# Expert stage of a small language-model tower: pairs of expert and 128-place block, sums kept in block buffers

## What was changed

The 8192 picked rows, put in the order of the experts, are numbered; a task is a pair of an expert and a block of 128 consecutive places that holds rows of it. There are at most 127 tasks, and the loop runs over 128, as before. A task loads 128 rows from a window of the expert's region that may begin before its first row, where zeros lie, so that its rows stand at their places in the block; VectorE adds its scaled outputs to the block's buffer in SBUF (64 blocks) and its destinations to the block's list. GpSimd waits for the last task of a block and scatters the block: 64 scatters in place of 128, each preceded by two small operations on the list. SyncE fetches each task's first weights (128 KB) from DRAM into one of eight buffers, beside the task's rows; ScalarE's copy falls away, and ScalarE takes both relu halves. The whole of the first weights is no longer loaded at the start; zero fills of the regions' heads and of the block buffers are added there. The table is computed in more steps (block, row and last task of each block).

```diff
-    NT = NE + (N * PICKS - 1) // P
+    NB = N * PICKS // P
+    NT = NB + NE - 1
     RING = 16
-    W_BUFS = 4
+    W_BUFS = 8
...
-        EW = FF + FC + FC * D
-        experts = sb("experts", [P, NE, EW])
+        experts = sb("experts", [P, NE, FC * D])
+        b1_T = sb("b1_T", [P, NE, FC])
+        y_blocks = sb("y_blocks", [P, NB + 1, D])
+        block_rows = sb("block_rows", [P, NB + 1])
+        no_row = sb("no_row", [P, 1])
+        rows_done = sb("rows_done", [P, NB])
+        weighed = sb("weighed", [P, 3, NE])
+        block_rows_i = sb("block_rows_i", [P, NB], U32)
...
-                sp.dma_start(experts[:, g * E:(g + 1) * E, 0:FF], W1[g].rearrange("e d f -> d e f")
-                             ).then_inc(s("experts_in"), 16)
-                sp.dma_start(experts[:, g * E:(g + 1) * E, FF + FC:EW],
+                sp.dma_start(experts[:, g * E:(g + 1) * E, :],
                              W2[g].rearrange("e (p c) d -> p e (c d)", c=FC)).then_inc(s("experts_in"), 16)
 
...
+            for k in range(4):
+                sp.dma_start(x_rows[k * NE // 4 * REGION:(k + 1) * NE // 4 * REGION, :].rearrange(
+                    "(e r) w -> r e w", r=REGION)[0:P], pad_rows[:].unsqueeze(1).broadcast_to([P, NE // 4, ROWLEN])
+                             ).then_inc(s("padded_first"), 16)
+            sp.dma_start(y_blocks[:], pad_rows[:, 0:D].unsqueeze(1).broadcast_to([P, NB + 1, D])
+                         ).then_inc(s("padded_first"), 16)
...
-            def rows_in(it, r):
-                row = sp.snap(row_regs[r], min_val=0, max_val=NE * REGION)
-
-                ge(sp, f"y_stored{r}", it * 16)
+            def rows_in(t, r, lane_):
+                row = sp.snap(row_regs[lane_], min_val=0, max_val=NE * REGION)
+
+                ge(sp, "y_summed", t - RING + 1)
+                ge(sp, "rows_kept", t - RING + 1)
                 sp.dma_start(x_t[:, r, :], x_rows[bass.ds(row, P), :]).then_inc(s(f"tile_loaded{r}"), 16)
 
-
-
-            sp.wait_ge(s("table_ready"), 3)
+            def w1_in(t, r, lane_):
+                e = sp.snap(e_regs[lane_], min_val=0, max_val=NE - 1)
+
+                ge(sp, "h_ps1", t - W_BUFS + 1)
+                sp.dma_start(w_now[:, r % W_BUFS, :], w1_rows[bass.ds(e, 1)].squeeze(0)
+                             ).then_inc(s(f"w1_now{r % W_BUFS}"), 16)
+
+            def task_regs(lo):
+                sp.load(row_regs, tab_r[0:1, lo])
+                sp.load(e_regs, tab_e[0:1, lo])
...
             for k in range(PADS):
-                lo = k * PR % RING
                 if k == 2:
                     sp.wait_ge(s("padded_third"), 16 * PR)
                 if 2 <= k < PADS - 1:
 
                     sp.wait_ge(s(f"padded{k % 2}"), 16 * PR * (k // 2))
-                sp.load(row_regs[lo:lo + PR], tab_r[0:1, k * PR:(k + 1) * PR])
+                task_regs(slice(k * PR, (k + 1) * PR))
                 if k + 3 < PADS:
                     sp.load(pad_regs, pad_at[0:1, (k + 3) * PR:(k + 4) * PR])
                 for r in range(PR):
-                    rows_in(k * PR // RING, lo + r)
+                    t = k * PR + r
+                    rows_in(t, t % RING, r)
+                    w1_in(t, t % RING, r)
                     if k + 3 < PADS:
                         pad(r, f"padded{k % 2}")
             with sp.Fori(NE // RING, NT // RING) as it:
-                sp.load(row_regs, tab_r[0:1, bass.ds(it * RING, RING)])
                 for r in range(RING):
-                    rows_in(it, r)
-
-            for r in range(RING):
-                sp.wait_ge(s(f"y_stored{r}"), 16 * (NT // RING))
+                    if r % PR == 0:
+                        task_regs(bass.ds(it * RING + r, PR))
+                    rows_in(it * RING + r, r, r % PR)
+                    w1_in(it * RING + r, r, r % PR)
+
+            sp.wait_ge(s("y_stored"), 16 * NB)
...
-            out_tiles = [pool.alloc_register(f"out_tiles{k}") for k in range(2)]
-            last_row = pool.to_reg(N * PICKS - 1)
-            for k in range(2):
-                pool.reg_mov(out_tiles[k], 1)
-            with pool.Fori(0, NT // RING) as it:
-                for r in range(RING):
-                    pool.wait_ge(s(f"y_tile{r % 2}"), out_tiles[r % 2])
-                    pool.reg_add(out_tiles[r % 2], out_tiles[r % 2], 1)
-                    nc.gpsimd.indirect_dma_start(
-                        y_rows, bass.IndirectOffsetOnAxis(ap=x_t[:, r, D:D + 1].bitcast(U32), axis=0),
-                        y_t[:, r, :], None, bounds_check=last_row, oob_is_err=False
-                    ).then_inc(s(f"y_stored{r}"), 16)
+            pool.wait_ge(s("table_ready"), TABLES)
+            for b in range(NB):
+                done = pool.value_load(block_last[0:1, b:b + 1], min_val=1, max_val=NT)
+                pool.wait_ge(s("y_summed"), done)
+                pool.wait_ge(s("rows_kept"), done)
+                nc.gpsimd.tensor_tensor(rows_done[:, b:b + 1], block_rows[:, b:b + 1], no_row[:], ALU.add
+                                        ).then_inc(s("block_done"), 1)
+                pool.wait_ge(s("block_done"), b + 1)
+                nc.gpsimd.tensor_copy(block_rows_i[:, b:b + 1], rows_done[:, b:b + 1]).then_inc(s("block_rows_here"), 1)
+                pool.wait_ge(s("block_rows_here"), b + 1)
+                nc.gpsimd.indirect_dma_start(
+                    y_rows, bass.IndirectOffsetOnAxis(ap=block_rows_i[:, b:b + 1], axis=0),
+                    y_blocks[:, b, :], None).then_inc(s("y_stored"), 16)
...
-                pe.wait_ge(s("w1_now"), it * RING + r + 1)
-                w1 = w_now[:, r % W_BUFS, 0:FF].rearrange("d (p c) -> d c p", c=FC)
+                pe.wait_ge(s(f"w1_now{r % W_BUFS}"), it * (16 * RING // W_BUFS) + 16 * (r // W_BUFS + 1))
+                w1 = w_now[:, r % W_BUFS, :].rearrange("d (p c) -> d c p", c=FC)
...
-                ge(pe, f"y_tile{r % 2}", it * (RING // 2) + r // 2)
-                w2 = experts[:, bass.ds(e, 1), FF + FC:EW].squeeze(1).rearrange("p (c d) -> p c d", c=FC)
+                ge(pe, "y_summed", it * RING + r - 1)
+                w2 = experts[:, bass.ds(e, 1), :].squeeze(1).rearrange("p (c d) -> p c d", c=FC)
...
-            def w1_copy(r, i):
-
+            def relu(it, r):
                 e = act.snap(regs[r], min_val=0, max_val=NE - 1)
-                if i is not None:
-
-                    ge(act, "hT0", i - W_BUFS + 1)
-                    ge(act, "hT1", i - W_BUFS + 1)
-                nc.scalar.copy(w_now[:, r % W_BUFS, :], experts[:, bass.ds(e, 1), 0:FF + FC].squeeze(1)
-                               ).then_inc(s("w1_now"), 1)
-
-            def relu(it, r):
-
-                act.wait_ge(s("w1_now"), it * RING + r + 1)
-                act.wait_ge(s("h_ps0"), it * RING + r + 1)
-                nc.scalar.activation(hT_t[:, r % 2, 0, :], h_bank[0][r % 2][:, 0:128], ACT.Relu,
-                                     bias=w_now[:, r % W_BUFS, FF:FF + 1]).then_inc(s("hT0"), 1)
-
-            def ids_in(it):
+
+                ge(act, "y_ps", it * RING + r - 1)
+                for k in range(FC):
+                    act.wait_ge(s(f"h_ps{k}"), it * RING + r + 1)
+                    nc.scalar.activation(hT_t[:, r % 2, k, :], h_bank[k][r % 2][:, 0:128], ACT.Relu,
+                                         bias=b1_T[:, bass.ds(e, 1), k:k + 1].squeeze(1)).then_inc(s(f"hT{k}"), 1)
...
+            tt.then(V.tensor_tensor_scan(row_end[:], weighed[:, 0, :], counts, 0.0, ALU.mult, ALU.add))
+            tt.did(V.tensor_tensor(row_beg[:], row_end[:], counts, ALU.subtract))
+            tt.then(V.tensor_scalar(cuts_i[:, 1, :], row_end[:], float(P - 1), None, ALU.add))
+            tt.then(V.tensor_copy(cuts_i[:, 0, :], row_beg[:]))
+            tt.then(V.tensor_scalar(cuts_i[:], cuts_i[:], 7, None, ALU.logical_shift_right))
+            tt.then(V.tensor_copy(cuts[:], cuts_i[:]))
+            tt.then(V.tensor_tensor(tasks_of, cuts[:, 1, :], cuts[:, 0, :], ALU.subtract))
+            tt.then(V.tensor_scalar(tasks_of, tasks_of, 1.0, None, ALU.max))
+            tt.then(V.tensor_tensor_scan(task_end[:], weighed[:, 0, :], tasks_of, 0.0, ALU.mult, ALU.add))
+            tt.then(V.tensor_scalar(task_le[:], task_end[:], lane[:, 0:1], None, ALU.is_le))
...
-            def relu(it, r):
-                dve.wait_ge(s("h_ps1"), it * RING + r + 1)
-                V.tensor_scalar(hT_t[:, r % 2, 1, :], h_bank[1][r % 2][:, 0:128],
-                                w_now[:, r % W_BUFS, FF + 1:FF + 2], 0.0, ALU.add, ALU.max).then_inc(s("hT1"), 1)
-
             def outputs(it, r):
-
-                ge(dve, f"y_stored{r}", it * 16)
+                b = dve.snap(regs[r], min_val=0, max_val=NB)
+                dve.wait_ge(s(f"tile_loaded{r}"), it * 16 + 16)
+
+                ge(dve, "rows_kept", it * RING + r)
+                V.tensor_tensor(block_rows[:, bass.ds(b, 1)], block_rows[:, bass.ds(b, 1)], x_t[:, r, D:D + 1], ALU.add
```

(149 more changed lines are left out.)

## The computation

```python
def _layernorm(x, axis=-1, eps=1e-05): ...

def reference(...):
    def _L0_attn_ref(x, W_q, W_k, W_v, W_o, ln_gamma, ln_beta):   # 16 sequences, T = D = 128, 8 heads
        ...
        attn = jax.nn.softmax(scores, axis=-1)
        ctx = jnp.einsum('bhts,bhsd->bhtd', attn, V)
        out = jnp.einsum('btd,ed->bte', ctx.transpose(0, 2, 1, 3).reshape(B, T, D), W_o)
        ...
    def _L0_ffn_ref(x, g1, g2, W1, b1, W2, b2):                   # G = E = 8, D = 128, inner width 256
        xt = x.reshape(-1, d)
        logits1 = xt @ g1
        v1, i1 = jax.lax.top_k(logits1, TOP_K_L1)                 # 2 of 8 groups
        w1 = jax.nn.softmax(v1.astype(jnp.float32), axis=-1).astype(x.dtype)
        c1 = jnp.sum(jax.nn.one_hot(i1, G, dtype=x.dtype) * w1[..., None], axis=1)
        logits2 = jnp.einsum('td,gde->tge', xt, g2)
        v2, i2 = jax.lax.top_k(logits2, TOP_K_L2)                 # 2 of 8 experts in each group
        w2 = jax.nn.softmax(v2.astype(jnp.float32), axis=-1).astype(x.dtype)
        c2 = jnp.sum(jax.nn.one_hot(i2, E, dtype=x.dtype) * w2[..., None], axis=2)
        h = jax.nn.relu(jnp.einsum('td,gedh->tgeh', xt, W1) + b1)
        y = jnp.einsum('tgeh,gehd->tged', h, W2) + b2
        group_out = jnp.einsum('tged,tge->tgd', y, c2)
        out = jnp.einsum('tgd,tg->td', group_out, c1)
        return out.reshape(B, S, d)
    h = _L0_tok_ref(...)                                          # embeddings, 16 x 128 tokens of 128 values
    h = h + _L0_attn_ref(_layernorm(h, axis=-1), ...)
    h = h + _L0_ffn_ref(_layernorm(h, axis=-1), ...)
    return h
```

## Where the time went without the edit

| What | Before |
|---|---|
| median of three runs | 438.5 us |
| span of the profiled execution | 437.1 us |
| TensorE, VectorE, GpSimd, ScalarE busy over the span | 65%, 69%, 58%, 42% |
| 320 to 340 us: TensorE, VectorE, ScalarE, GpSimd busy of 20 us | 19.03, 15.57, 11.72, 15.42 |
| granted TensorE clock in that stretch | 1.00 |
| DMA share and rate in that stretch | 0.31, 83 GB/s |
| output scatters on GpSimd | 128, mean 983 ns, 29.7 us of issue time between them |
| return loads of the outputs | 4 of 1024 KB, from 417.8 us |

### One profiled run, no edit

One profiled execution on the slowest core, in us unless ns is written; L12 is line 12 of the kernel. 1 busy time (PEld: TensorE's weight loads), 2 busy tenths in 40 slices (PEclk: granted clock), 3 DMA queues, 4 the chain that ended last, 5 costly groups with the idle time before them and its releaser, 6 DMA issues.

```text
span 437.1 us, 8925 instructions
## 1 busy us (share of the span) xinstructions
PE 285.1 (65%) x1995; PEld 228.9 (52%) x1996; DVE 301.5 (69%) x999; ACT 185.4 (42%) x567; POOL 253.7 (58%) x310
## 2 busy tenths in 40 slices
PE   2626879696759667513100597989999999989700
PEld 1523545454436443402000586979889898878500
DVE  4998854969895889794820375768778787666227
ACT  2002677664656474422200254546556565543100
POOL 6003323322487748887577276777777777777700
PEclk9976899896896796655555699999999999999555
DMA  3899990000001000101144455555333333221076
GB/s 56 216 349 353 348 300 3 0 2 1 0 31 43 24 8 26 51 25 56 37 129 121 96 137 118 138 130 131 89 91 81 89 90 92 73 50 31 3 246 234
DMA packets 57940, 44.79 MB, mean 102 GB/s; under 512 B 9068, under 2 KB 53704, under 8 KB 57912
## 3 DMA queue, kind: packets, MB, share of 16 engines
q1 hardware_dynamic: 48504, 34.33, 28.3%
q0 software_dynamic: 6144, 8.56, 6.3%
q10 hardware_dynamic: 3264, 1.59, 1.3%
HBM read 30.46 MB, written 18.16 MB: 111 GB/s over the span
## 4 chain that ended last, share of the span: by engine, by line
PE 28%; DVE 21%; issue 14%; POOL 13%; SPq 10%; DMA 7%; ACT 5%; POOLq 0%; ACTq 0%; DVEq 0%
PE M L724 8%; POOL dispatched_rows L474 7%; PE PT L714 5%; PE M L714 4%; SPq L324 4%; SPq L318 3%; POOL expert_outputs L515 3%; PE S L580 3%; PE S L707 3%; DMA experts<-expert_outputs 2%; POOL stage_area L426 2%; ACT stage_area L799 2%; DMA expert_outputs<-stage_area 2%; DMA stage_area<-dispatched_rows 1%; DVE h L1101 1%
## 5 line engine op out<-in xcount | busy, mean ns | idle before, releaser
L515 POOL DMA_INDIRECT expert_outputs<-stage_area x128 | 125.8, 983 | 47.6 <-issue 29.7
L946 ACT ACTIVATE stage_area<-PT,stage_area 128x128 f32<-128x128 f32 x128 | 46.9, 367 | 78.5 <-PE PT L714 78.1
L724 PE MATMUL M<-experts,stage_area 128*128 x512 | 79.0, 277 | 0.4
L426 POOL TENSOR_TENSOR stage_area<-stage_area,head_mask 128x512 f32<-128x512 f32 x32 | 34.2, 1089 | 73.7 <-ACT stage_area L790 73.7
L474 POOL DMA_INDIRECT dispatched_rows<-payload,pick_row x64 | 63.2, 988 | 22.1 <-issue 18.6
L724 PEld LDWEIGHTS M<-experts,stage_area 128*128 128x128 f32 x512 | 67.6, 192 | 1.1 <-issue 1.1
L707 PE MATMUL S<-ident,stage_area 128*128 128x128 f32 x128 | 37.3, 291 | 34.8 <-DMA stage_area<-dispatched_rows 29.3
L1410 DVE TENSOR_SCALAR stage_area<-M,stage_area 128x128 f32<-128x128 f32 x128 | 44.9, 351 | 21.7 <-PE M L724 18.8
L1399 DVE COPY stage_area<-S 128x128 f32<-128x128 f32 x128 | 36.1, 282 | 33.5 <-PE S L707 33.3
L939 ACT COPY stage_area<-experts 128x258 f32 x128 | 50.7, 398 | 19.7 <-issue 12.7
L714 PE MATMUL PT<-stage_area 128*128 128x128 f32 x256 | 53.5, 291 | 0.0
(11 more groups left out here) (205 smaller groups left out, 463.5 us busy)
## 6 DMA issues: line engine op xcount, KB each, us to landing
experts<-in_L_ffn_W_dram SPq DMA_DIRECT2D x16, 1024.0 KB, 12.0
stage_area<-dispatched_rows SPq DMA_DIRECT2D x128, 66.0 KB
experts<-expert_outputs SPq DMA_DIRECT2D x4, 1024.0 KB, 9.0
dispatched_rows<-pad_rows SPq DMA_DIRECT2D x57, 66.0 KB, 2.5
expert_outputs<-stage_area POOLq DMA_INDIRECT x128, 2.2
dispatched_rows<-payload,pick_row POOLq DMA_INDIRECT x64, 2.3
out_dram<-h ACTq DMA_DIRECT2D x4, 256.0 KB, 3.2
dispatched_rows<-pad_rows ACTq DMA_DIRECT2D x8, 66.0 KB, 3.5
```

Source lines behind the costliest of these rows:

```text
L426: nc.gpsimd.tensor_tensor(k_heads[:, j % 2, 4 * k:4 * k + 4, :], qkT[:, j % 2, 1:2, :].broadcast_to([P, 4, P]), head_mask[:, 4 * k:4 * k + ...
L515: nc.gpsimd.indirect_dma_start(y_rows, bass.IndirectOffsetOnAxis(ap=x_t[:, r, D:D + 1].bitcast(U32), axis=0), y_t[:, r, :], None, bounds_c ...
L724: ins = nc.tensor.matmul(y_bank[r % 2][:, 0:128], hT_t[:, r % 2, k, :], w2[:, k, :], start=(k == 0), stop=(k == FC - 1))
L946: nc.scalar.activation(hT_t[:, r % 2, 0, :], h_bank[0][r % 2][:, 0:128], ACT.Relu, bias=w_now[:, r % W_BUFS, FF:FF + 1]).then_inc(s("hT0"), 1)
```

## Expected

SyncE's issues were to bound the expert stage: 73 plus 107 us, 180 us from 240.8 us, then about 5 and 4 us, so return loads start near 430 us, not 417.8, about 13 us later: 452 us, range 442 to 466.

## On the chip

Slower: a run takes 8.9% more time than it did.

The changed kernel takes 478.4 us (476.67 to 479.47, four runs) against 438.6 us (438.0 to 439.53, four runs): a ratio of 1.0889, 95% interval 1.0841 to 1.0936. It is slower, as forecast, but by 39.8 us where 13.4 us were forecast, and outside the range. The profiled executions span 437.1 and 476.7 us, 39.6 us apart.

The account below looks back on a forecast made before the run.

Parts of the forecast that it names:

- the scatter wall: Expert stage before the change: GpSimd's 128 output scatters, one every 1.29 us, 165 us; halved, GpSimd needs some 83 us.
- a SyncE wall: Expert stage after the change: SyncE's queue sets the pace, 180 us from 240.8 us, last issue at about 421 us.
- the price of an issue: SyncE's queue: 0.54 us for each row load, zero fill or weight fetch; a register load 0.53 us.
- the stream of issues: All SyncE issues of the expert stage: 73 us for the first 40 tiles and 107 us for the rest, 180 us.
- the 40 tasks with fills: First 40 tiles on SyncE's queue: three issues each, three register loads per eight; 14.5 us per eight, 73 us.
- the other 88: Remaining tiles on SyncE's queue: two issues each, two register loads per eight; 9.7 us per eight, 107 us.
- the end: From SyncE's last issue to the return loads: landing and last tile about 5 us, last block's work about 4 us.
- the longer table: Table computation before the expert stage: its added steps cost nothing, since SyncE waited 6.1 us for the dispatch after it.
- the case that SyncE keeps up with TensorE: Last 88 tiles: fetches issue faster than priced, TensorE's 1.03 us holds, issues end near 404 us, time 434 us.

## Afterwards

### Why the prediction was right in direction and wrong in size

- **Main cause.** The change took the pace from GpSimd's output scatters and gave it to SyncE's queue, which now issues the rows, the zero fills and a fetch of first weights for every task. SyncE's stream of issues ran from 240.0 to 447.5 us, and TensorE's last expert tile moved from 401.7 to 451.6 us. With the fetches issued from ScalarE's queue, all else kept, the kernel took 438.5 us in place of 478.4 us, at 1.27 us per task with SyncE waiting for free row buffers; with half the bytes per fetch but as many issues it took 478.9 us. So it is the issuing, not the bytes.
- **Right: the scatter wall goes, a SyncE wall comes.** The prediction said that 64 scatters in place of 128 would free GpSimd and that SyncE would pace the stage. GpSimd waited 99.0 us for blocks afterwards, and the profile shows no wait of SyncE between its first and last task.
- **Wrong: the price of an issue.** The prediction put every issue on SyncE's queue at 0.54 us, from the first group of eight row loads and eight fills in the kernel before, which has no waits yet and constants everywhere. That made 180 us for the stream of issues; it took 207 us. The first group of the changed kernel fits (14.5 us, as forecast), but the later groups with fills take 16.1 to 17.3 us, and in the loop the issues stand 0.61 to 0.67 us apart and a group takes 11.6 to 11.8 us where 9.7 was forecast: 7 us more over the 40 tasks with fills, 20 us over the other 88. These 27 us are the miss of 26 us, but for small sums at the end.
- **What makes an issue dearer.** In the changed kernel's trace the next issue starts 0.52 to 0.55 us after the one before it where no wait stands between them, mostly 0.57 us after it with one wait on a constant, and mostly 0.63 to 0.65 us after it with two. Writing the loop out, which makes waits and table places constant and drops the loop, brought a task from 1.28 to 1.20 us, the last issue 5.5 us forward and the kernel to 474.5 us: so much of the 20 us is the loop's own handling. No run took the waits away; that they make most of the rest is read from the spacing. About half of the 7 us over the first 40 tasks are single longer steps (a row load of 1.94 us, a fetch of 1.04 us and the like), whose cause no run shows.
- **What the trace of before would have told.** Its second to fourth groups, of the same sixteen issues and two register loads, took 10.9, 11.4 and 10.2 us, not 9.7. Less the register loads that is 0.61 us for an issue, such longer steps included, and the same sum with it gives some 200 us.
- **Off by small sums: the end.** The prediction put 9 us from the last issue to the loads that return the outputs, an estimate; it was 6.9 us. It left out that TensorE's products for the output biases come after the last tile. Before, these 12 us lay beneath the last scatters; after, the sums of the four picks start at 462.7 us, right behind the last bias, 8.3 us behind the start of the return loads where it had been 5.6 us. The two nearly cancel, which is luck.
- **Right: the longer table costs nothing.** The prediction gave it the 6.1 us that SyncE waited for the dispatch. The wait fell to 2.8 us, and SyncE's first group began at 240.0 us, where it had been 240.8 us.
- **How little the halved scatters could give.** For the case that SyncE keeps up with TensorE the prediction named 434 us, 4 us less than before. With fetches for the first eight tasks only, which takes most of the new issues away, the kernel took 430.7 us, 8 us less than before, and TensorE ended its tiles at 401.2 us, as before the change. The ring of sixteen row buffers had let TensorE run ahead of the 128 scatters: from its 33rd to its 97th tile it took 18.1 us for sixteen, against 17.9 us without the fetches, and only the last 31 tiles took longer, by 5 us. So these 5 us and the 16 us tail of scatters behind the last tile were to be had; the bias products fill half of the tail.
- The Trainium skill, in "DMA: Bandwidth & Descriptors", section "Issuing engines are not separate DMA queues", states that starting DMAs from several engines saves only the time in which a sequencer starts them, "which is usually small relative to the DMA itself". Here it was not small: SyncE's issues in the loop stood 0.61 to 0.67 us apart, the rows landed 2.0 us (median) after their issue, and with the fetches on ScalarE's queue the kernel was 39.9 us shorter.

### What to carry to other kernels

Count the DMA issues per tile on the queue that makes them, and compare the number of issues times their distance, not the 0.33 us that the record of one shows, with the pace of the tile: two issues and their share of register loads, 1.46 us, were already more than TensorE's 1.12 us. Take that distance from issues that carry the same waits and loops as the new ones, and from more than one group of them. When a pacer goes, look first at where the engine behind it already stands: a ring of buffers may have let it run ahead, and then little more than the tail is to be gained.

### What the runs showed of the hardware that was not expected

- In the changed kernel the same 0.33 us issue on SyncE's queue is followed by the next one after 0.52 to 0.55 us with no wait between them, mostly 0.57 us with one wait on a constant, mostly 0.63 to 0.65 us with two, and in a loop with waits on register values after mostly 0.61 to 0.62 us with one and 0.63 to 0.67 us with two.
- With the fetches on its queue, ScalarE ran two relus of 0.37 and 0.36 us and a DMA issue of 0.34 us in 1.03 us per task: the second relu begins 0.1 us before the first one's record ends, and the issue 0.2 us before the second one's does. Its two register loads of about 1 us each at every change of sixteen tasks left it 2.5 to 3.2 us without a relu.
